# Output projection of an attention block in three f16 products instead of one f32 product, with two vector stages moved to other engines

**Profile.** One profiled execution on the slowest core, in us unless ns is written; L12 is line 12 of the kernel. 1 busy time (PEld: TensorE's weight loads), 2 busy tenths in 40 slices (PEclk: granted clock), 3 DMA queues, 4 the chain that ended last, 5 costly groups with the idle time before them and its releaser, 6 DMA issues.

```text
span 674.7 us, 12569 instructions
## 1 busy us (share of the span) xinstructions
PE 636.7 (94%) x4618; PEld 384.0 (57%) x4618; DVE 443.6 (66%) x876; ACT 348.8 (52%) x578; POOL 359.1 (53%) x448
## 2 busy tenths in 40 slices
PE   7879989998999999989999999999999999999996
PEld 6756445554544444434445444478846886488842
DVE  4968777666777888875565567666674667556643
ACT  4544666655665555555344432367623773267610
POOL 5785567776764544555355545977531433223420
PEclk8989999999999999999999999999999999999999
DMA  9454434333334332434115100000001000000001
GB/s 227 110 143 119 112 99 115 92 82 80 81 83 95 87 86 82 116 126 136 32 32 141 32 0 1 31 33 1 1 17 48 1 1 1 32 33 1 1 17 47
DMA packets 55644, 43.44 MB, mean 64 GB/s; under 512 B 31200, under 2 KB 45600, under 8 KB 55584
## 3 DMA queue, kind: packets, MB, share of 16 engines
q1 hardware_dynamic: 51072, 36.19, 20.0%
q0 software_dynamic: 3232, 6.29, 3.2%
q10 hardware_dynamic: 1280, 0.16, 0.2%
HBM read 26.77 MB, written 12.71 MB: 59 GB/s over the span
## 4 chain that ended last, share of the span: by engine, by line
PE 73%; DVE 10%; issue 5%; ACT 5%; POOL 5%; DMA 1%; POOLq 0%; SPq 0%; ACTq 0%; DVEq 0%
PE PS L1687 20%; PE PS L1737 11%; PE PS L1554 10%; PE PS L1566 7%; PE PS L1587 7%; PE PS L1509 4%; PE PS L1426 3%; DVE rowmax L1133 2%; PE PS L1455 2%; ACT REG_P L810 2%; PE PS L1527 1%; PE PS L1530 1%; PE PS L1511 1%; DMA REG_P<-in_L_attn_Wuv 1%; PE PS L1578 1%
## 5 line engine op out<-in xcount | busy, mean ns | idle before, releaser
L810 ACT ACTIVATE REG_P<-PS,kscale 128x512 f32<-128x512 f32 x160 | 106.9, 689 | 89.1 <-PE PS L1527 49.9
L1133 DVE TENSOR_REDUCE rowmax<-PS 128x1 f32<-128x512 f32 (+3 forms) x176 | 108.6, 631 | 62.6 <-PE PS L1511 62.3
L1687 PE MATMUL PS<-OT,REG_W 128*128 128x256 f16 x1152 | 132.1, 273 | 1.6 <-ACT STK L912 1.2
L1687 PEld LDWEIGHTS PS<-OT,REG_W 128*128 128x128 f16 x1152 | 112.0, 98 | 18.2 <-issue 2.4
L579 POOL TENSOR_SCALAR_AFFINE_SELECT REG_P<-REG_P 128x256 f32<-128x256 f32 (+1 forms) x160 | 59.4, 377 | 68.6 <-ACT REG_P L810 67.7
L1509 PE MATMUL PS<-STK 96*128 96x512 f16 (+3 forms) x256 | 64.6, 304 | 7.8 <-DVE rowmax L1133 7.6
L1566 PE MATMUL PS<-WoT,OT 128*128 128x512 f32 x128 | 64.8, 600 | 1.0 <-DVE REG_W L1076 0.6
L1587 PE MATMUL PS<-OT,REG_W 128*128 128x512 f16 x256 | 59.5, 379 | 0.0
L1737 PE MATMUL PS<-REG_P 128*128 128x512 f16 x192 | 57.1, 379 | 0.4 <-POOL REG_P L720 0.4
L1737 PE MATMUL PS<-STK,REG_P 128*128 128x512 f16 x192 | 57.1, 379 | 0.0
L715 POOL TENSOR_TENSOR REG_P<-w_e,REG_P 128x512 f16<-128x512 f32 x24 | 27.8, 1157 | 45.9 <-ACT REG_P L943 45.9
(11 more groups left out here) (194 smaller groups left out, 1216.4 us busy)
## 6 DMA issues: line engine op xcount, KB each, us to landing
REG_W<-in_L_attn_x SPq DMA_DIRECT2D x32, 256.0 KB, 2.9
STK<-SX SPq DMA_DIRECT2D x48, 128.0 KB, 3.1
STK<-SK SPq DMA_DIRECT2D x48, 128.0 KB, 3.5
SX<-REG_W SPq DMA_DIRECT2D x16, 256.0 KB, 3.3
SK<-REG_W SPq DMA_DIRECT2D x16, 256.0 KB, 2.3
out_x<-WoT SPq DMA_DIRECT2D x16, 256.0 KB, 2.0
REG_W<-in_L_ffn_w_gate POOLq DMA_DIRECT2D x4, 512.0 KB, 3.6
REG_W<-in_L_ffn_w_up POOLq DMA_DIRECT2D x4, 512.0 KB, 3.6
```

The source lines that it names most:

```text
L810: act.activation(prob[:, n % 2, k, :], bank(2 + v % 2), ACT.Exp, scale=kscale[:, 2:3])\
L1133: dve.tensor_reduce(rowmax[:, n % 2, heads[0]:heads[-1] + 1, s], PS[:, u % 2, 0:len(heads) * w].rearrange("p (i c) -> p i c", c=w), AX.X, ...
L1687: last = pe.matmul(dst[:, m, :].rearrange("p (s t) -> p s t", t=P), w(m, kk), xs(kk, part), start=(start and m + kk + part == 0), stop=(m ...
```

**Starting point.**

- median of 3 runs (lowest to highest): 678.11 us (676.3 to 680.62)
- the profiled execution: 676.46 us, span 674.7 us
- TensorE (PE) busy: 636.7 us, 94%
- VectorE (DVE) busy: 443.6 us, 66%
- POOL busy: 359.1 us, 53%
- ScalarE (ACT) busy: 348.8 us, 52%
- share of the chain that ended last: PE / DVE / issue / ACT / POOL: 73% / 10% / 5% / 5% / 5%

**Reference program.**

```python
w = softmax(where(tril, q_lat @ c.T / sqrt(L), -inf))
oh = (w @ v) @ Wo_h                       # Wuv and Wo_h are folded by the kernel
attn = oh.transpose(0, 2, 1, 3).reshape(B, S, E) @ Wo.T + bo
x1 = x + layernorm(attn)
x2 = layernorm(x1)
fuse = silu(x2 @ Wg * s_gate) * (x2 @ Wu * s_up)
out = x1 + layernorm(fuse @ Wd * s_down)
```

**Patch.** The projection's f32 product becomes three f16 products: high by high, high by low and low by high. For this the weights are scaled by their peak and split into f16 parts in the setup; the outputs are scaled through the matrix of ones that sums the exponentials (it now holds a bound of the values), copied into an f32 buffer, normalised there by POOL, and split: ScalarE writes the high part, POOL the low part. VectorE undoes both scales as it adds the bias. Two stages of mixing move: the residual sum `x1_sum` from VectorE to POOL, and the scaled second normalisation `x2` from VectorE to ScalarE; some stages are called in later slots. The first scores now wait for the bound of the values.

```diff
-        WoT = sb("WoT", [P, GROUPS, EMB], f32)
+        WoT = sb("WoT", [P, 2, GROUPS, EMB], f16)
+        wsum = sb("wsum", [P, HD], f32)
+        unscale = sb("unscale", [P, 4], f32)
...
+        O32 = w_e2[:, 0:SEQ]
...
-        OT = sb("OT", [P, QUADS, SEQ], f32)
+        OT = sb("OT", [P, QUADS, SEQ_TILES, 2, P], f16)
...
-                pool.tensor_tensor(OT[:, n, :], OT[:, n, :], RA[:, :], ALU.mult).then_inc(o_scaled, 1)
+                pool.tensor_tensor(O32[:, :], O32[:, :], RA[:, :], ALU.mult).then_inc(o_scaled, 1)
+
+            def outputs_low(n):
+                pool.wait_ge(o_high, n + 1)
+                pool.tensor_tensor(OT[:, n, :, 1, :], by_tile(O32), OT[:, n, :, 0, :], ALU.subtract).then_inc(o_low, 1)
...
+            def x1_sum(t):
+
+                pool.wait_ge(o_x_in[t % 2], (t // 2 + 1) * 16)
+                pool.wait_ge(o_y_ln, t + 1)
+                pool.tensor_tensor(x1[:, t, :], o_y[:, t % 2, :], o_x[:, t % 2, :], ALU.add).then_inc(o_x1_raw, 1)
...
-                mixing(slot, [(5, y_scale), (9, x1_scale), (12, x2_low)])
+                mixing(slot, [(5, y_scale), (7, x1_sum), (10, x1_scale), (13, x2_low)])
+                n = due(slot, EVAC_AT + 5)
+                if n is not None:
+                    outputs_low(n)
...
+            def output_weights_high(k):
+                act.wait_ge(setup_dve, nth(SETUP_DVE, "woscale"))
+                act.activation(WoT[:, 0, k, :], wo_f32[:, k, :], ACT.Copy, scale=unscale[:, 2:3]).then_inc(setup_act, 1)
...
-                act.activation(OT[:, n, :], bank(4), ACT.Copy).then_inc(o_copied, 1)
+                wait(act, o_low, n)
+                act.activation(O32[:, :], bank(4), ACT.Copy).then_inc(o_copied, 1)
+
+            def outputs_high(n):
+                act.wait_ge(o_scaled, n + 1)
+                act.activation(OT[:, n, :, 0, :], by_tile(O32), ACT.Copy).then_inc(o_high, 1)
...
+            def x2(t):
+
+                st = small[:, t % 4, 32:]
+                act.wait_ge(o_x1_shift, t + 1)
+                wait(act, o_lo_ready, t - 1)
+                if t == 0:
+                    act.wait_ge(p_sT_done, TILES)
+                act.activation(o_x2[:, t % 2, :], x1[:, t, :], ACT.Identity, scale=st[:, 9:10], bias=st[:, 10:11])\
+                    .then_inc(o_x2_ready, 1)
...
-                mixing(slot, [(6, y_norm), (11, x2_high), (15, lambda t: x2_T(t) if t < 7 else None), (19, since(7, x2_T))])
+                mixing(slot, [(6, y_norm), (12, x2), (12, x2_high), (15, lambda t: x2_T(t) if t == 6 else None),
+                              (18, lambda t: x2_T(t) if t < 6 else None), (19, since(7, x2_T))])
...
+            def output_weight_peak(k, low):
+
+                dve.wait_ge(setup_act, nth(SETUP_ACT, f"woT{k}"))
+                at = 24 + k if low else 20 + k
+                dve.tensor_reduce(scratch[:, at:at + 1], wo_f32[:, k, :], AX.X, ALU.min if low else ALU.max)
...
+                    dve.wait_ge(setup_pe, nth(SETUP_PE, "valuebound"))
+                    link(dve.tensor_reduce(unscale[:, 0:1], bank(3), AX.X, ALU.max))
+                    link(dve.tensor_scalar(unscale[:, 0:1], unscale[:, 0:1], 1e-30, LATENT_MAX / VALUE_BOUND,
+                                           ALU.max, ALU.mult))
+                    dve.tensor_scalar(wsum[:, :], ones[:, 0:HD], unscale[:, 0:1], None, ALU.mult).then_inc(setup_dve, 1)
...
+                dve.wait_ge(setup_pe, nth(SETUP_PE, "wopeakall"))
+                link(dve.tensor_scalar(unscale[:, 1:2], bank(7)[:, 0:1], 1e-30, 1.0 / WO_BOUND, ALU.max, ALU.mult))
+                dve.tensor_scalar(unscale[:, 3:4], unscale[:, 0:1], unscale[:, 1:2], None, ALU.mult)
+                dve.reciprocal(unscale[:, 2:3], unscale[:, 1:2]).then_inc(setup_dve, 1)
...
+            def output_weights_low(k):
+                dve.wait_ge(setup_act, nth(SETUP_ACT, f"wohigh{k}"))
+                dve.scalar_tensor_tensor(WoT[:, 1, k, :], wo_f32[:, k, :], unscale[:, 2:3], WoT[:, 0, k, :],
+                                         ALU.mult, ALU.subtract).then_inc(setup_dve, 1)
...
-                dve.tensor_tensor(o_y[:, t % 2, :], bank(6), bo_all[:, :], ALU.add)\
+                dve.scalar_tensor_tensor(o_y[:, t % 2, :], bank(6), unscale[:, 3:4], bo_all[:, :], ALU.mult, ALU.add)\
                     .then_inc(o_y_raw, 1)
...
-            def x1_sum(t):
-
-                dve.wait_ge(o_x_in[t % 2], (t // 2 + 1) * 16)
-                dve.wait_ge(o_y_ln, t + 1)
-                dve.tensor_tensor(x1[:, t, :], o_y[:, t % 2, :], o_x[:, t % 2, :], ALU.add).then_inc(o_x1_raw, 1)
...
-            def x2(t):
-
-                st = small[:, t % 4, 32:]
-                dve.wait_ge(o_x1_shift, t + 1)
-                wait(dve, o_lo_ready, t - 1)
-                if t == 0:
-                    dve.wait_ge(p_sT_done, TILES)
-                dve.tensor_scalar(o_x2[:, t % 2, :], x1[:, t, :], st[:, 9:10],
-                                  st[:, 10:11], ALU.mult, ALU.add).then_inc(o_x2_ready, 1)
...
-                mixing(slot, [(4, y), (4, y_bn), (4, y_aggregate), (4, y_var_eps), (6, y_mean_shift), (7, x1_sum),
-                              (7, x1_bn), (8, x1_aggregate), (8, x1_var_eps), (10, x1_mean_shift), (10, x2)])
+                mixing(slot, [(4, y), (4, y_bn), (4, y_aggregate), (4, y_var_eps), (6, y_mean_shift), 
+                              (9, x1_bn), (9, x1_aggregate), (9, x1_var_eps), (11, x1_mean_shift)])
...
+                    pe.matmul(bank(3), ones[:, :], absU, start=True, stop=True).then_inc(setup_pe, 1)
...
-                    pe.wait_ge(setup_dve, nth(SETUP_DVE, "vb"))
+                    pe.wait_ge(setup_dve, nth(SETUP_DVE, "valuebound"))
...
-                        stationary = V[:, SEQ_TILES * b + t, GH * g + a, :] if part == 0 else ones[:, 0:HD]
+                        stationary = V[:, SEQ_TILES * b + t, GH * g + a, :] if part == 0 else wsum[:, :]
...
             def project(t, g):
                 b, s = divmod(t, SEQ_TILES)
+                if t == 0 and g == 0:
+                    pe.wait_ge(setup_act, nth(SETUP_ACT, "wohigh3"))
+                    pe.wait_ge(setup_dve, nth(SETUP_DVE, "wolow3"))
                 if g == 0:
-                    pe.wait_ge(o_scaled, GROUPS * (b + 1))
+                    pe.wait_ge(o_low, GROUPS * (b + 1))
                     wait(pe, o_y_raw, t)
                     pe.wait_ge(p_klo_ready, min(t + 12, QUADS))
                     pe.wait_ge(p_prod_ready, TILES)
-                last = pe.matmul(bank(6), OT[:, GROUPS * b + g, P * s:P * s + P], WoT[:, g, :],
-                                 start=(g == 0), stop=(g == GROUPS - 1))
+                for i, (part, weights) in enumerate(((0, 0), (0, 1), (1, 0))):
+                    last = pe.matmul(bank(6), OT[:, GROUPS * b + g, s, part, :], WoT[:, weights, g, :],
+                                     start=(g == 0 and i == 0), stop=(g == GROUPS - 1 and i == 2))
                 if g == GROUPS - 1:
                     last.then_inc(o_proj_done, 1)
...
-                             [(14, lambda t: x2_transposes(t) if t < 7 else None), (17, since(7, x2_transposes))])
+                             [(14, lambda t: x2_transposes(t) if t == 6 else None),
+                              (17, lambda t: x2_transposes(t) if t < 6 else None), (17, since(7, x2_transposes))])
```

More of the change, by code:

```diff
@@ L39 @@
 KEY_BOUND = 256.0
+VALUE_BOUND = 16384.0
+WO_BOUND = 16384.0
 LATENT_MAX = 11.5
@@ L50 @@
 SETUP_PE = ["mean", "vecT", "wuvT", "bdoT", "U", "G", "wukT", "bdqT", "N", "A", "fuseT",
[L51 to L54, removed]
+            "keybound", "M", "keybias", "fuseall", "vb", "valuebound", "woT0", "woT1", "woT2", "woT3", "bo",
+            "wopeakT", "wopeakall"]
+SETUP_DVE = ["ones", "bdzero", "Wc", "vecT", "gU", "absU", "fusemax", "N", "wukT", "bdqT", "absA", "gA", "fusered",
+             "bounds", "bA", "M", "bU", "keybias", "fusebound", "vb", "valuebound", "wopeak", "wopeakred", "woscale",
+             "wolow0", "wolow1", "wolow2", "wolow3"]
+SETUP_ACT = ["wuvT", "bdoT", "G", "N", "woT0", "woT1", "woT2", "woT3", "bo", "wohigh0", "wohigh1", "wohigh2", "wohigh3"]
 def nth(order, name):
@@ L100 @@
 WO_AT, BO_AT = 0, 11
+PEAK_AT, PEAK_ROW_AT, PEAK_ALL_AT, SPLIT_AT = 15, 55, 66, 70
 DOWN_AT = FEED_AT + 2 * ITILES
@@ L219, in block_kernel @@
         vec_rows = carve(REG_P, 7680, [P])
-        gA, bA, absA, gU, bU = (carve(OT, EMB * n, [EMB]) for n in range(5))
+        gA, bA, absA, gU, bU, absU = (carve(OT, EMB * n, [EMB]) for n in range(6))
+        wo_f32 = carve(OT, 12 * EMB, [GROUPS, EMB])
         p_prod = carve(REG_W, 0, [EMB])
@@ L236, in block_kernel @@
         x1 = carve(V, 0, [TILES, EMB])
-        x2T = flat(OT).bitcast(f16).rearrange("p (q s h c) -> p q s h c", s=SEQ_TILES, h=2, c=P)
+        x2T = flat(OT).rearrange("p (q s h c) -> p q s h c", s=SEQ_TILES, h=2, c=P)
         w_gu = REG_W[:, 0:2 * GROUPS * INTER].rearrange("p (m k n) -> p m k n", m=2, k=GROUPS)
@@ L244, in block_kernel @@
```

(72 more changed lines are left out.)

**Estimate beforehand.** The prediction took TensorE to bound the kernel where the change acts. From 678.1 us it took 7.6 and 5 us of gains and added 1 us for POOL and 4 us for the setup: about 670.5 us, 80% between 664 and 681 us.

**After the run.** Slower: a run takes 2.5% more time than it did.

The changed kernel took 694.05 us (median of 4 runs, 693.58 to 697.68) against 678.7 us for the kernel before (4 runs); the ratio is 1.0252, 95% interval 1.0208 to 1.0295: 2.5% slower. The forecast was 670.5 us with a range of 664 to 681 us, so it missed on both the side and the size. The profiled execution took 694.27 us, with a span of 692.6 us.

The account below looks back on a forecast made before the run.

Parts of the forecast that it names:

- the charge for the setup: Setup, ahead of the first scores: eight reductions and four splitting passes, some 8 us of VectorE, not the sole limit; charged 4 us.
- strongest way to the other side: POOL's residual sum waits for ScalarE, VectorE for the sum: 16 tiles lose about 1 us each, near 685 us; slower 0.15.
- POOL's term: Residual sums and low parts on POOL, 16 of each at about 1.27 us; 24 of 50 us idle, so charged 1 us.
- TensorE's term: Projections: three f16 products take 0.21 us less than one f32 product; 64 such products, gross gain 13.5 us.
- 5 us were counted: Attention stretch: seven tiles (28 products) gain 5.9 us, of which 5 us count because VectorE also holds TensorE up.
- all of 7.6 us was counted: Feed-forward's first chunk: nine tiles (36 products) where TensorE never rests gain 7.6 us, counted whole.

**Why the forecast was wrong.**

**The main cause.** The change is slower because, four times in the attention stage, once for each quarter of the output weights that is split, VectorE stands 1.1 to 1.8 us in program order until ScalarE has written the high part, with TensorE's next row maximum behind it. TensorE idles 1.7 to 1.9 us each time, and a stretch of 3.4 us or more at half its clock (0.51) comes with each gap. Over these four quads (a quad is a sequence and four heads) TensorE idles 7.3 us more than before and takes 8.6 us longer for the same matmuls, which is the whole of the 15.9 us lost there. With ScalarE's passes called three slots earlier, and nothing else altered, the kernel took 683.8 us instead of 694.05 us, and these quads lost 4.9 us. With the waits kept and VectorE's pass behind each cut to one column (0.63 us instead of 1.16 us) it still took 692.6 us, with half clock at all four, and the quads lost 13.9 us. So it is mainly the wait, not the added work. The same waits put into the kernel before came out shorter (at most 1.2 us) and cost 2.0 us there; whether their length or the lack of the other new passes spared that kernel was not measured apart.

**The step that failed first** was the charge for the setup: eight reductions and four splitting passes were counted as some 8 us of VectorE, in a stage where it isn't the sole limit, and charged 4 us. The reductions were charged fairly: from quad 0 to quad 3, while they run, the kernel loses 2.2 us. The price of the bound of the values is not settled, as quad 0 came 0.2 us late in this trace and between 0.4 us early and 3.8 us late in the traces of the later variants. The splits were priced by the busy time of their passes. At the four splits the kernel lost 15.9 us, where 4 us were charged for the whole setup: the price lay in a wait between two engines that run in order, and in the clock that came with TensorE's gap, neither of which the sum had a term for. The forecast's strongest way to the other side put the waits into the residual sums, at 1 us for each of 16 tiles and about 685 us; the larger part of the loss lay elsewhere.

**POOL's term, 1 us for the residual sums and the low parts of the outputs, was too small as well.** It was priced by POOL's idle time; the cost lay in what a residual sum holds up. Begun 0.03 us before VectorE's small negation of the row maxima (128x16), it makes that operation 1.27 us long instead of 0.18 us, in five quads. With the residual sum called one slot later in the attention stage, on top of ScalarE's earlier passes, the time fell from 683.8 to 675.6 us; the traces show 5.6 us of it in the quads where the two had met.

**TensorE's term was right in its price, wrong in what it is worth.** Three f16 products take 0.65 us where one f32 product took 0.86 us, and the projections' busy time fell by 14.3 us (forecast 13.5).

- In the attention stage, 5 us were counted. From quad 7 to quad 15 the trace gains 3.0 us. Against the rest stand five waits of 1.1 to 1.4 us, with a half-clock stretch of 3.4 us (from 314.4 us) behind the last: TensorE waits there for a VectorE transposition that comes late behind the long negation. With the residual sum one slot later these waits went.
- In the first feed-forward chunk all of 7.6 us was counted, since TensorE was busy there for 20.00 of 20 us. From the last quad to the second chunk the kernel lost 1.8 us instead. Once its products were shorter TensorE was no longer the last to finish, as the stretches of the changed kernel show (length, then TensorE's busy time first):

```profile
320.00:340.00 20.00, 17.98 (x135) 7.69 (x133) 9.59 (x25) 12.59 (x20) 14.08 (x24) 1.00 0.32 99
340.00:360.00 20.00, 18.79 (x133) 8.87 (x133) 6.54 (x16) 10.55 (x16) 8.86 (x10) 1.00 0.09 27
360.00:380.00 20.00, 16.12 (x90) 7.78 (x91) 9.67 (x27) 10.82 (x18) 15.71 (x18) 0.98 0.52 125
```

The wait that ended most of this idle time is the low part of the second normalisation on POOL, which TensorE's transposes need (total, times, longest):

```profile
PE PS L1684 <- POOL REG_W L642: 4.1, 2, 2.6
```

It stands in one queue with the residual sum and the low parts of the outputs, both new to POOL, and, at 371.67 us, with 1.9 us of issuing the loads of the down weights. With the residual sum and the loads called later, this stretch gained 1.7 us: still not the 7.6 us. What each of the moved stages costs there by itself was not measured.

**What the change is worth with these collisions eased.** With the high parts three slots earlier, the residual sum one slot later and the loads six slots later, the kernel took 674.3 us, 0.9954 of the kernel before (0.9929 to 0.998). So the idea gains about 0.5%, where 1.1% was forecast; waits of 1.57 and 1.75 us for POOL's low parts are still in its trace.

**What to carry to other kernels.**

Price a new pass that crosses engines by who waits for it in program order, and what stands behind the waiter, not by its busy time: four waits of 1.1 to 1.8 us on an engine with idle time cost 11.0 us of the kernel, since they starved the engine that bounds it. An engine that is busy for the whole of a stretch can stop being the limit once its work shrinks, as TensorE did here, so a gain there may be counted in full only after looking at which engine finishes next. And look, slot by slot, at what VectorE does while a stage moved to POOL runs.

**What the hardware showed that was not expected.**

Short gaps on TensorE can come with half the clock, but their length alone does not tell when. At the splits, gaps of 1.67 to 1.89 us, and of 1.14 to 1.36 us with VectorE's pass cut to one column, came with 3.4 us or more at half clock eight times of eight; ahead of the first in the changed kernel the engine had been busy for 3.14 of 6 us (148 to 154 us). Elsewhere in the changed kernel gaps of like length came with none: three of 1.04 us (the first ends at 84.31 us), four of 1.12 to 1.28 us behind the residual sums, and one of 1.57 us (it ends at 340.72 us). Behind a gap of 1.42 us no half clock came in the kernel before (it ends at 298.95 us), but 3.4 us of it came in the kernel before with the four waits added (300.90 us); behind one of 0.77 us it came in two traces and not in a third. What decides between them these runs do not show.

A POOL operation can hold up a tiny VectorE operation for nearly its whole length: the negation of the row maxima (128x16), begun 0.03 us after POOL's residual sum (128x512), ended at 249.32 us, and the residual sum at 249.28 us. The Trainium skill, "SBUF — State Buffer", section "SBUF: two separate sides", says that VectorE in its two-port modes and GpSimd (POOL) share a pair of ports under an exclusive lock: who starts first holds it for the whole instruction and the other is blocked. The trace agrees in its times, though no row names the mode: 1.27 us against 0.18 us, in five quads of five in which the residual sum began first; in the one quad in which the negation began first, 0.79 us ahead, it took 0.18 us.
